# The first batch's front of a 16-batch chain: transposed on TensorE instead of by DMA, in slots written out by hand

## The chip, the cores and the metric

The kernel runs on one core of one Trainium2 chip. The metric is the device time of one execution in microseconds, as the median of several runs; all numbers of the trace come from one profiled execution.

## What is computed

The input `x` has 16 batches of 512 x 512. Each goes through four residual steps:

```
x = x + stencil(x; zX, zY, zR)      # zX*lap_x + zY*lap_y + zR*x*(1-x), one gate of each kind per batch
x = x + adapter1(x)                 # LN(x + relu(x Wd + bd) Wu + bu) * g + b, weights picked by an id per batch
x = x + adapter2(x)                 # the same form, another table of weights, another id per batch
x = x + scan(x)                     # over the 16 batches in order:
      h   = LN(gelu(x_l W1 + b1)) * g1 + be1          # 512 -> 2048
      phi = LN(h W2 + b2) * g2 + be2                  # 2048 -> 512
      s   = (1 - a_l) s + a_l phi                     # a_l = sigmoid(alpha_l)
      every 4th l:  s = LN(gelu([s, s of 2 before] Wt + bt)) * gt + bet
```

All products are made to f32 accuracy from f16 halves: a value is split in a high and a low f16 part, and three of the four products are summed.

## The kernel before

A batch is cut in four row tiles of 128 rows (index j or r). The left side of each product must be transposed, so a tile is copied to its high f16 half (ScalarE, into `hl`), its low half is formed (VectorE, L771), and a DMA transposition issued by SP (L431) writes both halves into `ft` (for adapter 1, t = 0, and adapter 2, t = 1) or `x3t` (for the hidden layer, t = 2). That is the event `T, t, m, j` for batch m.

The hidden layer has four blocks of 512 columns for each row tile, so 256 blocks in all. The program is written as slots: slot g holds block g of x W1 (`up_block`, L1021), block g - 3 of h W2 (`down_block`, L1035), and a list of events, `SLOT[g]`. Every engine walks through the slots in order and does its part of each event, and waits on counting semaphores for the others; within a slot the order on an engine is that of its loop. Slots -9 to -1 come ahead of the first block. The events that matter here:

- `LP`, `L0`: the stencil of a row tile ("lap"). For batch 0 VectorE does nearly all of it (`first_lap`, L938 to L942). For later batches POOL does the sums (`lap`: x, lh, lh, la at L511), ScalarE one scaled copy and VectorE two instructions (la, x).
- `CW`, `UA`, `UB`: an adapter's weights and bias rows are split in halves. `LR`, `LU`, `LV` are SP's loads of them.
- `D`: the product into the bottleneck of 128 (L1002), then relu and high half on ScalarE and the low half `zs` on VectorE. `U`: the product back (L1072, L1074), then y, the mean and the variance and the norm on VectorE, with the root (`rstd`, two small instructions on `tiny`) on POOL between, and `xr` as its result.
- `XG`: POOL adds the norm's shift to the residual row.
- `W1`: a quarter of W1 (1 MB) is split: ScalarE the high half, VectorE the low.
- `CS`, `CA`, `CB`, `CM`: the column sums of W2, weighted with g1 and be1, as f32 products (L1050), their spreading to all partitions by two products (L1056), and the rows formed from them. `CE` (VectorE) and `CG`, `CP` (ScalarE, POOL) scale and centre W2's 16 chunks, `LH`, `LO` split them.
- `SA`, `PA`, `PB`: statistics and norm of a finished row tile of the hidden layer and the state's update.

Batch 0 has its row tiles staggered by the table `FRONT`: a row tile's D, U and T follow each other in slots -8 to 5. Later batches are placed by `place_front`, some 13 to 16 slots ahead of their first block, and their stencil by `place_lap`. The gates (zX, zY, zR, alpha) are loaded to all 128 partitions by four DMAs (L753), the first three quarters of W1 and the first of W2 right behind them on ScalarE's queue. SP issues the load of batch 0 first and the two id vectors behind it.

Of the kernel before, what the change touches and what calls it, by code (L numbers as in the profile page):

```python
# [72 lines left out]


FRONT = (
    dict(l=-8, t0=-7, d0=-6, u0=-5, t1=-4, d1=-3, u1=-2, t2=-1),
    dict(l=-7, t0=-5, d0=-4, u0=-3, t1=-2, d1=-1, u1=0, t2=1),
    dict(l=-5, t0=-3, d0=-2, u0=-1, t1=0, d1=1, u1=2, t2=3),
    dict(l=-3, t0=-1, d0=0, u0=1, t1=2, d1=3, u1=4, t2=5),
)  # L80


def place_first():
    for j, f in enumerate(FRONT):
        SLOT[f["l"] - 1].append(("LP", 0, j))
        SLOT[f["l"]].append(("L0", 0, j))
        SLOT[f["t0"]].extend([("T", 0, 0, j), ("XG", 0, 0, j)])
        SLOT[f["t1"]].append(("T", 1, 0, j))
        SLOT[f["t1"] + 1].append(("XG", 1, 0, j))
        SLOT[f["t2"]].append(("T", 2, 0, j))  # L90
        SLOT[f["u0"]].append(("U", 0, 0, j))
        SLOT[f["u1"]].append(("U", 1, 0, j))
    for j, f in enumerate(FRONT):
        SLOT[f["d0"]].append(("D", 0, 0, j))
        SLOT[f["d1"]].append(("D", 1, 0, j))
# [49 lines left out]
for _c, _events in {  # L145
    -8: [("CW", 0), ("W2L", 1)], -7: [("W1", 0), ("UA", 0), ("W2L", 2)],
    -6: [("UB", 0), ("W1", 1), ("LR", 1), ("W1L", 3), ("W2L", 3), ("BG",)],
    -5: [("CW", 1), ("LU", 1)] + [("CS", c) for c in range(4)],
    -4: [("UA", 1), ("W1", 2), ("B1",)] + [("CS", c) for c in range(4, 9)],
    -3: [("UB", 1), ("LV", 1), ("LR", 2)] + [("CS", c) for c in range(9, 14)],  # L150
    -2: [("W1", 3), ("CA",)],
    -1: [("CM",)] + [("CG", c) for c in range(8, 12)] + [("CE", c) for c in range(4)] + [("CP", c) for c in range(8, 12)] + [("LH", 0)],
    0: [("LO", 0)] + [("CG", c) for c in range(12, 16)] + [("CE", c) for c in range(4, 8)] + [("CP", c) for c in range(12, 16)] + [("LH", 1)],
    1: [("LO", 1), ("LH", 2)], 2: [("LO", 2), ("LH", 3), ("SI",)], 3: [("LO", 3)],
    5: [("SB",)],
    9: [("WTL", 0)], 11: [("WT", 0)], 12: [("WTL", 1)], 15: [("WT", 1)], 16: [("B2L",)], 18: [("B2",)],
}.items():
    SLOT[_c].extend(_events)
# [969 lines left out]
```

## Time and profile before

| | us |
|---|---|
| median of 3 runs | 1843.94 |
| lowest, highest | 1839.62, 1847.74 |
| the profiled execution | 1844.96 |
| its span in the trace | 1842.4 |
| TensorE busy | 1706.4 (93%) |
| VectorE busy | 1343.8 (73%) |
| POOL busy | 823.9 (45%) |
| ScalarE busy | 792.3 (43%) |
| granted TensorE clock, mean | 0.981 |

An engine's busy time counts its instructions alone, and matmuls are pipelined, so that a busy TensorE is not TensorE at its peak. The shares are means over the whole span: what happens ahead of the first block and what happens in the middle have different limits, and each is read in a stretch of its own.

### The profile page before, as it was taken

The page shows a single profiled execution, that of the slowest core. Times are in us where ns is not written, and L with a number is a line of the kernel's source. Part 1 is how long each engine was busy: PE and PEld are TensorE (multiplying, and loading weights), DVE is VectorE, ACT ScalarE, POOL GpSimd, SP SyncE. Part 2 cuts the span into 40 slices and gives each one's busy share as a digit, 9 for nine tenths or more (in the row PEclk, how much of TensorE's full clock was granted, in tenths as well). Part 3 has the DMA queues.
Part 4 walks back from the last instruction along what each step waited for, and adds up shares of the span by engine and source line. Part 5 has one row for each costly group of instructions (what it writes and reads, how often), then busy time and mean ns, then how long its engine had stood idle before and what let it go on. Part 6 is the DMA issues. An engine that isn't in the chain of part 4 may idle for free.

```text
span 1842.4 us, 25553 instructions
## 1 busy us (share of the span) xinstructions
PE 1706.4 (93%) x7805; PEld 761.4 (41%) x7805; DVE 1343.8 (73%) x2036; ACT 792.3 (43%) x1780; POOL 823.9 (45%) x1068
## 2 busy tenths in 40 slices
PE   1648879999999999999999999999999999999997
PEld 0213334444444444444444444444444444444443
DVE  4787668878776877878776787878778687877433
ACT  2344434443444444444444444444444344444331
POOL 2274345545444545545444454545444354543112
PEclk9779989999999999999999999999999999999999
DMA  8326655665645565565646356475646446555422
GB/s 286 86 62 133 143 117 107 125 127 107 136 101 132 101 125 125 105 140 116 147 94 148 82 104 139 107 156 113 144 98 123 96 104 148 113 112 101 80 56 52
DMA packets 563988, 216.22 MB, mean 117 GB/s; under 512 B 516328, under 2 KB 532744, under 8 KB 561162
## 3 DMA queue, kind: packets, MB, share of 16 engines
q1 hardware_dynamic: 560732, 207.23, 53.9%
q10 hardware_dynamic: 3120, 7.37, 1.1%
q8 instruction: 62, 1.02, 0.2%
q14 instruction: 74, 0.61, 0.1%
HBM read 71.91 MB, written 16.78 MB: 48 GB/s over the span
## 4 chain that ended last, share of the span: by engine, by line
PE 41%; DVE 21%; POOL 12%; issue 11%; DMA 7%; SPq 4%; ACT 3%; DVEq 0%; POOLq 0%; ACTq 0%
PE phi L1035 16%; PE hp L1021 15%; DMA late<-late 5%; DVE late L771 4%; POOL tiny L511 4%; PE fp L1092 4%; DVE tiny L806 3%; POOL lh L511 3%; DVE y L771 3%; DVE xr L771 2%; POOL x L511 2%; DVE hl L771 2%; PE fp L1002 2%; POOL la L511 2%; PE fp L1074 2%
## 5 line engine op out<-in xcount | busy, mean ns | idle before, releaser
L1021 PE MATMUL hp<-w1s,x3t 128*128 128x512 f16 x3072 | 713.5, 382 | 34.1 <-DVE late L771 32.6
L1035 PE MATMUL phi<-w2s,late 128*128 128x512 f16 x3072 | 705.7, 380 | 0.0
L511 POOL TENSOR_TENSOR tiny<-tiny 128x1 f32<-128x1 f32 x544 | 263.9, 485 | 739.3 <-DVE tiny L775 511.4
L1021 PEld LDWEIGHTS hp<-w1s,x3t 128*128 128x128 f16 x3072 | 300.2, 98 | 409.0 <-DVE late L771 40.4
L1035 PEld LDWEIGHTS phi<-w2s,late 128*128 128x128 f16 x3072 | 301.0, 98 | 363.9 <-issue 2.9
L639 ACT ACTIVATE hp<-hp 128x512 f32<-128x512 f32 x256 | 148.8, 581 | 365.5 <-PE hp L1023 364.2
L631 ACT ACTIVATE hl<-xr 128x512 f16<-128x512 f32 x128 | 80.5, 629 | 378.8 <-DVE xr L771 365.3
L771 DVE SCALAR_TENSOR_TENSOR late<-hp,late 128x512 f16<-128x512 f32 x256 | 174.5, 682 | 69.8 <-ACT late L645 69.5
L771 DVE SCALAR_TENSOR_TENSOR xr<-y,tiny,xr 128x512 f32<-128x512 f32 x128 | 172.8, 1350 | 69.2 <-POOL tiny L511 69.2
L631 ACT ACTIVATE late<-hp 128x512 f16<-128x512 f32 x256 | 153.0, 598 | 85.3 <-DMA late<-late 78.1
L645 ACT ACTIVATE late<-hp 128x512 f16<-128x512 f32 x256 | 151.4, 591 | 0.0
L511 POOL TENSOR_TENSOR xr<-xr,late 128x512 f32<-128x512 f32 x52 | 66.0, 1270 | 181.0 <-DVE late L771 163.2
L771 DVE SCALAR_TENSOR_TENSOR la<-x,coef,la 128x512 f32<-128x512 f32 x64 | 56.0, 875 | 106.2 <-POOL la L511 106.1
L771 DVE SCALAR_TENSOR_TENSOR y<-fp,xr 128x512 f32<-128x512 f32 x128 | 87.6, 684 | 44.4 <-PE fp L1074 44.1
L1002 PE MATMUL fp<-ft,ws 128*128 128x512 f16 (+1 forms) x396 | 83.8, 362 | 35.5 <-DMA ft<-hl 35.5
L511 POOL TENSOR_TENSOR lh<-xin 128x510 f32<-128x510 f32 x120 | 110.8, 942 | 0.0
L771 DVE SCALAR_TENSOR_TENSOR hl<-xr,hl 128x512 f16<-128x512 f32 x128 | 97.1, 758 | 15.7 <-ACT hl L631 8.3
L511 POOL TENSOR_TENSOR xr<-x,vec 128x512 f32<-128x512 f32 x64 | 88.2, 1379 | 45.0 <-DMA vec<-in_L_cond_ln_b 26.7
L1074 PE MATMUL fp<-ws,zs 128*128 128x512 f16 x372 | 103.6, 388 | 0.0
L771 DVE SCALAR_TENSOR_TENSOR y<-y,tiny,vec 128x512 f32<-128x512 f32 x124 | 96.5, 778 | 4.8 <-DVE tiny L775 0.4
L1023 PE MATMUL hp<-b1r,ones 128*128 128x512 f16 x256 | 97.3, 380 | 0.0
L806 DVE BATCH_NORM_STATS2 tiny<-y 128x6 f32<-128x512 f32 x128 | 88.9, 695 | 4.4
(122 smaller groups left out, 1658.0 us busy)
## 6 DMA issues: line engine op xcount, KB each, us to landing
xin<-in_x SPq DMA_DIRECT2D x16, 1024.0 KB
out<-xr SPq DMA_DIRECT2D x48, 256.0 KB, 3.0
wraw<-in_L_cond_W SPq DMA_DIRECT2D x32, 256.0 KB, 3.1
xin<-in_x SPq DMA_DIRECT2D x32, 252.0 KB
wraw<-in_L_cond_down_w SPq DMA_DIRECT2D x16, 256.0 KB, 2.9
wraw<-in_L_cond_up_w SPq DMA_DIRECT2D x16, 256.0 KB, 3.6
vec<-in_L_cond_ln_g SPq DMA_DIRECT2D x16, 256.0 KB, 3.8
vec<-in_L_cond_ln_b SPq DMA_DIRECT2D x16, 256.0 KB, 4.5
```

The source lines that it names most:

```text
L511: pool.tensor_tensor(out_, a, b, op).then_inc(done, 1)
L631: act.activation(out_, in_, ACT.Copy, scale=scale).then_inc(done, 1)
L639: act.activation(h, h, ACT.Gelu, scale=1.0 / WS, accum_out=hst[:, n % 2, 0, fc:fc + 1])\
L645: act.activation(hs[:, b, 1], h, ACT.Square, accum_out=hst[:, n % 2, 1, fc:fc + 1]).then_inc(sq_done, 1)
L771: dve.scalar_tensor_tensor(out_, a, sc, b, op0, op1).then_inc(done, 1)
L806: dve.bn_stats(bn, y[:, :]).then_inc(bnf_done, 1)
L1002: last = pe.matmul(out_, lhs(u, a), rhs(v, b), start=(q == 0 and t == 0), stop=(q == n - 1 and t == 2))
L1021: pe.matmul(h, x3t[:, u, k, j * P:(j + 1) * P], w1s[:, v, k, cols], start=(k == 0 and u == 0 and v == 0), stop=False)
L1023: pe.matmul(h, ones[:, 0], b1r[:, cols], start=False, stop=True).then_inc(w1_done, 1)
L1035: last = pe.matmul(phi[:, n % 2], ht[:, q % 4, u, k], w2s[:, v, NT * fc + k], start=(fc == 0 and k == 0 and t == 0), stop=(fc == FB - 1 an ...
L1074: last = pe.matmul(bank, zs[:, u, j * P:(j + 1) * P], ws_of(w)[:, v, 1], start=False, stop=(u == 1))
L1092: last = pe.matmul(fp[:, 3], left, wts[:, v, NT * h + k], start=False, stop=(h == 0 and k == NT - 1 and t == 2))
```

## The change

Batch 0 leaves the DMA transposition. A new event `X, t, j` has TensorE transpose a row tile by four products with an identity matrix (now 128 x 128) into one PSUM bank; ScalarE copies the bank to the high half at its place in `ft` or `x3t`, and VectorE forms the low half there (event `XL`). The table `FRONT` goes; all events of slots -9 to 7 are written out by hand. PSUM banks of the adapters rotate over four for batch 0 and over three later.

The gates are loaded as one row of 64 numbers, spread to all partitions by a product with a row of ones, and copied by VectorE. SP issues the ids ahead of batch 0, the second adapter's `vec` in its first list, and the four rows (`rows`) in slot -4. ScalarE issues W1's three quarters behind its part of the first lap. b1 is loaded and split in two halves. The places of W2's first two quarters are exchanged, and the column sums' copy goes from VectorE to ScalarE. Batch 1's and 2's fronts are placed later by up to three slots, and batch 1's and 2's laps in other slots.

```diff
-FIRST = {1: (1, 2, 3, 4), 2: (-3, -2, 0, 1)}
+FIRST = {1: (2, 3, 4, 5), 2: (0, 1, 2, 3)}
 def place_front(m):
-    b += 2 * (m == 1)
+    b += (0, 3, 1)[m] if m < 3 else 0
...
     at(8, ("LV", 2 * m + 1), ("LU", 2 * m + 1), ("CW", 2 * m + 1))
+    b = 16 * (m - 1) + ((0, 2, 1)[m] if m < 3 else 0)
     at(9, ("UA", 2 * m + 1))
...
-    for r, c in enumerate((15, 16, 17, 18) if m == 1 else (7, 8, 14, 15)):
+    for r, c in enumerate({1: (16, 17, 18, 19), 2: (14, 15, 16, 17)}.get(m, (7, 8, 14, 15))):
...
+    -8: [("WL", 0), ("WL", 1), ("WL", 2), ("W2L", 0)],
+    -7: [("L0", 0, 0), ("CW", 0), ("LP", 0, 1), ("UA", 0)],
+    -6: [("UB", 0)],
+    -5: [("X", 0, 0), ("XL", 0, 0), ("L0", 0, 1), ("D", 0, 0, 0), ("XG", 0, 0, 0), ("WH", 0), ("LP", 0, 2),
+         ("LR", 1), ("LU", 1), ("W2L", 1)],
...
+    -1: [("XG", 1, 0, 1), ("W1", 3), ("X", 2, 0), ("XL", 2, 0), ("L0", 0, 3), ("U", 1, 0, 1)] + chunks("CS", 9, 13),
+    0: [("X", 2, 1), ("U", 0, 0, 2), ("X", 0, 3)] + chunks("CS", 13, 16) + [("CA",), ("LX", 1)],
+    1: [("XG", 0, 0, 3), ("XL", 2, 1), ("XL", 0, 3), ("CB",), ("X", 1, 2), ("D", 0, 0, 3), ("CM",)],
+    2: [("XG", 1, 0, 2), ("XL", 1, 2), ("U", 0, 0, 3), ("D", 1, 0, 2), ("LH", 0)] + chunks("CE", 0, 4)
+       + chunks("CG", 8, 12) + chunks("CP", 8, 12),
...
+    4: [("XG", 1, 0, 3), ("XL", 1, 3), ("X", 2, 2), ("LO", 1), ("D", 1, 0, 3), ("LH", 2)],
...
+                if e[0] == "X":
+                    t, j = e[1:]
+                    if t == 0:
+                        pe.wait_ge(l0x, j + 1)
+                    else:
+                        pe.wait_ge(xn_done, UP[t - 1, 0, j] + 1)
+                    bank = take(e)
+                    for k in range(NT):
+                        last = pe.transpose(bank[:, k * P:(k + 1) * P], turn_src(t, 0, j)[:, k * P:(k + 1) * P], ident)
+                    last.then_inc(tr_done, 1)
...
+                    copy(cross_dst(t, j, 0), cross_bank(t, j), xhi_done)
...
+                    stt(cross_dst(t, j, 1), cross_bank(t, j), 1.0, cross_dst(t, j, 0), ALU.mult, ALU.subtract, xlo_done)
...
-                act.dma_start(cin[:, n], spread(t).to_broadcast([P, L])).then_inc(s_cin, 16)
-            for k in range(NT - 1):
-                act.dma_start(w1_raw[k], w1[k * P:(k + 1) * P, :]).then_inc(s_w1ld[k], 16)
-            load_w2(0)
+                act.dma_start(cinr[:, n * L:(n + 1) * L], spread(t)).then_inc(s_cin, 16)
...
+            pe.matmul(hp[:, 1, 0:4 * L], ident[0:1, 0:1].to_broadcast([1, P]), cinr[:, :], start=True, stop=True)\
+                .then_inc(s_cinp, 1)
```

The order of the instructions shows what moves. First TensorE, at the very start of the program (`ft` is the transposed tile, `x1` the stencil's result, `xr` a norm's, `cinr` the gates' row). Before:

```order
L1002 MATMUL fp<-ft,ws 128x128 x12
L1043 MATMUL fp<-ident,brow 128x32
L1072 MATMUL fp<-ubs,ones 128x512
L1074 MATMUL fp<-ws,zs 128x512 x3
L1050 MATMUL phi<-late,bg1 2x512 x4
```

Now:

```order
L1144 MATMUL hp<-cinr,ident 128x64
L1085 MATMUL fp<-ident,x1 128x128 x4
L1032 MATMUL fp<-ft,ws 128x128 x12
L1085 MATMUL fp<-ident,x1 128x128 x4
L1118 MATMUL fp<-ubs,ones 128x512
L1120 MATMUL fp<-ws,zs 128x512 x3
L1032 MATMUL fp<-ft,ws 128x128 x12
L1076 MATMUL hp<-ident,brow 128x32
L1085 MATMUL fp<-ident,xr 128x128 x4
```

The gates' product stands first, and the transpositions of row tile 0 and 1 stand between D and U in TensorE's own order.

Next TensorE around block 0 (`hp<-w1s,x3t`); `phi<-..,bg1` are column sums, `phi<-late,ident` and `fp<-late,ident` their spreading. Before:

```order
L1056 MATMUL phi<-late,ident 128x512
L1056 MATMUL fp<-late,ident 128x512
L1072 MATMUL fp<-ubs,ones 128x512
L1074 MATMUL fp<-ws,zs 128x512 x3
L1002 MATMUL fp<-ft,late 128x128 x12
L1021 MATMUL hp<-w1s,x3t 128x512 x12
```

Now:

```order
L1093 MATMUL phi<-wts,bg1 2x512
L1085 MATMUL fp<-ident,xr 128x128 x4
L1118 MATMUL fp<-late,ones 128x512
L1120 MATMUL fp<-late,zs 128x512 x3
L1093 MATMUL phi<-wts,bg1 2x512 x4
L1054 MATMUL hp<-w1s,x3t 128x512 x12
L1056 MATMUL hp<-b1r,ones 128x512
L1085 MATMUL fp<-ident,xr 128x128 x4
```

Five column sums (the last of them the first row), the transposition for x3t, U and four more column sums now stand ahead of block 0, and a transposition right behind it; the spreading comes after block 1.

Last POOL in slots -1 to 3 (`wts<-wts,rows` is the centring of W2, `tiny` the root of a norm, x1 to la a lap of batch 1). Before:

```order
L511 TENSOR_TENSOR la<-la,xin 128x512
L511 TENSOR_TENSOR wts<-wts,rows 128x512 x4
L511 TENSOR_TENSOR tiny<-tiny 128x1 x2
L511 TENSOR_TENSOR x1<-xin 128x512
L511 TENSOR_TENSOR lh<-xin 128x510
L511 TENSOR_TENSOR lh<-xin 128x2
L511 TENSOR_TENSOR la<-la,xin 128x512
L511 TENSOR_TENSOR wts<-wts,rows 128x512 x4
L511 TENSOR_TENSOR xr<-xr,late 128x512
```

Now, in slots 2 and 3:

```order
L524 TENSOR_TENSOR tiny<-tiny 128x1 x2
L524 TENSOR_TENSOR wts<-wts,rows 128x512 x4
L524 TENSOR_TENSOR x1<-xin 128x512
L524 TENSOR_TENSOR lh<-xin 128x510
L524 TENSOR_TENSOR lh<-xin 128x2
L524 TENSOR_TENSOR la<-la,xin 128x512
L524 TENSOR_TENSOR tiny<-tiny 128x1 x2
L524 TENSOR_TENSOR wts<-wts,rows 128x512 x4
```

The two groups of centrings stood behind the laps of row tiles 0 and 1 of batch 1; now they stand ahead of the laps of row tiles 2 and 3, each behind the root of a norm of batch 0.

## Rows read from the trace of the kernel before

**Rows 1.** Stretches of the span: busy us (count) of each engine, granted clock, DMA share, GB/s

```profile
core 0: us, PE busy (x) PEld busy (x) DVE busy (x) ACT busy (x) POOL busy (x), PEclk, DMA share, GB/s
0.00:12.30 12.30, 0.00 (x0) 0.00 (x0) 0.94 (x7) 1.70 (x3) 4.88 (x20) 1.00 0.70 253
12.30:87.50 75.20, 31.89 (x113) 10.91 (x113) 49.26 (x66) 22.70 (x33) 12.88 (x12) 0.88 0.62 183
87.50:149.70 62.20, 31.92 (x142) 13.84 (x143) 53.66 (x58) 33.02 (x58) 41.83 (x34) 0.76 0.32 69
149.70:259.70 110.00, 93.05 (x407) 40.32 (x406) 79.58 (x117) 42.88 (x92) 50.98 (x63) 0.94 0.59 122
259.70:420.00 160.30, 155.75 (x711) 69.34 (x710) 120.82 (x184) 74.12 (x170) 78.46 (x98) 0.99 0.62 129
```

**Rows 2.** Chain of waits, 0 to 260 us: start, us, what

```profile
4.02 6.42 DMA ids<-in_itok_B
...
24.00 11.38 DMA ft<-hl
...
201.54 3.40 DMA tiny<-in_L_cond_b
```

**Rows 3.** Timeline of TensorE, 0 to 260 us: start, us, instruction

```profile
35.46 1.44 PE L1002 MATMUL fp<-ft,ws 128*128 128x128 f16 x12 [35.46 <-DMA ft<-hl]
36.83 0.31 PE L1043 MATMUL fp<-ident,brow 32*128 32x32 f32 x1
41.97 0.61 PE L1072 MATMUL fp<-ubs,ones 128*128 128x512 f16 x1 [4.83 <-DVE zs L771]
...
43.79 4.68 PE L1050 MATMUL phi<-late,bg 128*2 128x512 f32 x8
...
78.08 2.07 PE L1056 MATMUL phi<-late,ident 2*128 2x512 f32 x2 [5.45 <-DVE late L847]
...
87.54 4.15 PE L1021 MATMUL hp<-w1s,x3t 128*128 128x512 f16 x12 [1.47 <-DMA x3t<-hl]
```

**Rows 4.** Timeline of VectorE, 0 to 170 us

```profile
12.37 0.69 DVE L938 TENSOR_TENSOR x<-xin 128x512 f32<-128x512 f32 x1
...
15.15 0.75 DVE L771 SCALAR_TENSOR_TENSOR x<-lh,coef,la 128x512 f32<-128x512 f32 x1
...
45.88 0.68 DVE L771 SCALAR_TENSOR_TENSOR y<-fp,xr 128x512 f32<-128x512 f32 x1
...
48.83 0.75 DVE L771 SCALAR_TENSOR_TENSOR xr<-y,tiny,xr 128x512 f32<-128x512 f32 x1 [0.51 <-POOL tiny L511]
...
143.00 0.75 DVE L771 SCALAR_TENSOR_TENSOR x<-lh,coef,la 128x512 f32<-128x512 f32 x1
...
157.21 0.68 DVE L771 SCALAR_TENSOR_TENSOR late<-hp,late 128x512 f16<-128x512 f32 x1
```

**Rows 5.** VectorE's groups by form, 0 to 160 us: count, busy us, mean ns, idle before

```profile
L771 DVE SCALAR_TENSOR_TENSOR xr<-y,tiny,xr 128x512 f32<-128x512 f32 x8 | 10.7, 1332 | 8.1 <-POOL tiny L511 8.1
...
L771 DVE SCALAR_TENSOR_TENSOR hl<-x,hl 128x512 f16<-128x512 f32 x8 | 5.4, 680 | 7.4 <-ACT hl L631 7.4
L771 DVE SCALAR_TENSOR_TENSOR y<-fp,xr 128x512 f32<-128x512 f32 x8 | 5.4, 679 | 0.0
L771 DVE SCALAR_TENSOR_TENSOR w1s<-xr,w1s 128x2048 f16<-128x2048 f32 x2 | 4.6, 2288 | 3.1 <-ACT w1s L631 3.1
...
L771 DVE SCALAR_TENSOR_TENSOR zs<-fp,zs 128x128 f16<-128x128 f32 x8 | 2.2, 280 | 0.0
...
L771 DVE SCALAR_TENSOR_TENSOR late<-wraw,late 128x1024 f16<-128x1024 f32 x1 | 1.2, 1218 | 0.0
```

**Rows 6.** Timeline of POOL, 0 to 170 us

```profile
114.34 7.88 POOL L511 TENSOR_TENSOR wts<-wts,rows 128x512 f32<-128x512 f32 x4
...
124.66 1.26 POOL L511 TENSOR_TENSOR x<-xin 128x512 f32<-128x512 f32 x1
...
127.92 1.72 POOL L511 TENSOR_TENSOR la<-la,xin 128x512 f32<-128x512 f32 x1
135.10 1.14 POOL L511 TENSOR_TENSOR tiny<-tiny 128x1 f32<-128x1 f32 x2 [5.47 <-DVE tiny L775]
```

More of the change, by code:

```diff
@@ L70, in place_front @@
         at(10, ("LR", 2 * m + 2))
[L75 to L95, printed above, removed]
 def place_lap(m):
@@ L144 @@
     place_mix(_n)
[L145 to L158, printed above, removed]
+for _c, _event in {9: ("WTL", 0), 11: ("WT", 0), 12: ("WTL", 1), 15: ("WT", 1), 16: ("B2L",), 18: ("B2",)}.items():
+    SLOT[_c].append(_event)
 def find(kinds):
@@ L169 @@
 SHIFT = {e[1:]: i for i, e in enumerate(find(("XG",)))}
-BANK_USE = find(("D", "U"))
-BANK = {e: i % 3 for i, e in enumerate(BANK_USE)}
+CROSS = {e[1:]: i for i, e in enumerate(find("X"))}
+BANK, LAST_IN = {}, {}
+_users = {}
+for _i, _e in enumerate(find(("D", "U", "X"))):
+    BANK[_e] = _i % (4 if _e[0] == "X" or _e[2] == 0 else 3)
+    LAST_IN[_e] = _users.get(BANK[_e])
+    _users[BANK[_e]] = _e
 def down_of(y, m, j):
@@ L319, in wait_turn, with wait_vec, cross_dst, cross_bank @@
                 eng.wait_ge(xt_ld[(i - 1) % 2], 16 * ((i - 1) // 2 + 1))
+        def wait_vec(eng, w):
+            if w == 1:
+                eng.wait_ge(vec1_ld, 32)
+            else:
+                eng.wait_ge(vec_ld, max(w, 1) * 32)
+        def cross_dst(t, j, u):
+            return (ft if t < 2 else x3t)[:, u, :, j * P:(j + 1) * P]
+        def cross_bank(t, j):
+            return fp[:, BANK["X", t, j]].rearrange("p (k q) -> p k q", k=NT)
         def rows_of(ap):
@@ L447, in event @@
                     load_up(e[1])
+                if e[0] == "RW":
+                    for n, t in enumerate((b2, g2, be2, gt)):
+                        sp.dma_start(rows[:, n], spread(t).to_broadcast([P, D])).then_inc(s_rows, 16)
                 if e[0] == "W1L":
@@ L490, in _ @@
                 sp.dma_start(brow[16 * n:16 * n + 16], t.rearrange("(c p) -> c p", p=P)).then_inc(s_brow, 16)
-            sp.dma_start(b1_raw, spread(b1).to_broadcast([2, F])).then_inc(s_b1ld, 16)
-            for n, t in enumerate((b2, g2, be2, gt)):
-                sp.dma_start(rows[:, n], spread(t).to_broadcast([P, D])).then_inc(s_rows, 16)
+            for n in range(2):
+                sp.dma_start(b1_raw[n], spread(b1[n * F // 2:(n + 1) * F // 2]).to_broadcast([2, F // 2]))\
+                    .then_inc(s_b1ld, 16)
+            load_vec(1)
             for g in sorted(SLOT):
@@ L850, in event @@
                     dve.wait_ge(s_rows, 4 * 16)
-                    dve.tensor_tensor(crow, phi[:, 1], crow, ALU.add).then_inc(s_cs, 1)
-                    dve.tensor_scalar(mean, fp[:, 3], 1.0 / F, None, ALU.mult).then_inc(s_cs, 1)
+                    dve.tensor_tensor(crow, phi[:, 0], crow, ALU.add).then_inc(s_cs, 1)
+                    dve.tensor_scalar(mean, phi[:, 1], 1.0 / F, None, ALU.mult).then_inc(s_cs, 1)
                 if e[0] == "B1":
-                    dve.wait_ge(s_b1m, 1)
-                    stt(b1r[0:2], b1_raw, WS, b1r[0:2], ALU.mult, ALU.subtract, s_b1)
+                    for n in range(2):
+                        dve.wait_ge(s_b1m, n + 1)
+                        half = b1r[0:2, n * F // 2:(n + 1) * F // 2]
+                        stt(half, b1_raw[n], WS, half, ALU.mult, ALU.subtract, s_b1)
+                if e[0] == "XL":
+                    t, j = e[1:]
+                    dve.wait_ge(xhi_done, CROSS[t, j] + 1)
+                    stt(cross_dst(t, j, 1), cross_bank(t, j), 1.0, cross_dst(t, j, 0), ALU.mult, ALU.subtract, xlo_done)
                 if e[0] == "CE":
@@ L1054, in event @@
                     pe.wait_ge(s_cs, 1)
-                    for n, bank in enumerate((phi[:, 1], fp[:, 3])):
+                    for n, bank in enumerate((phi[:, 0], phi[:, 1])):
                         mm = pe.matmul(bank, ident[0:2, n:n + 1].to_broadcast([2, P]), sums, start=True, stop=True)
@@ L1060, in event @@
                     w, cols, src = 2 * m + y_, tile_cols(j), ft_of(y_, m)
-                    for i in range(NT) if j is None else (j,):
-                        wait_turn(pe, y_, m, i)
+                    if m == 0:
+                        pe.wait_ge(xlo_done, CROSS[y_, j] + 1)
+                    else:
+                        for i in range(NT):
+                            wait_turn(pe, y_, m, i)
                     pe.wait_ge(wc_lo, w + 1)
```

115 lines of the change are left out of this document (73 added, 42 removed).

## The prediction

> **What bounds the kernel now.** I read the stretches first. After 259.7 us TensorE is busy for 155.75 of 160.3 us: from there the products of the hidden layer set the pace, and the change does not touch them. The loss lies ahead of that. Until 12.3 us nothing is computed; from 12.3 to 87.5 VectorE works for 49.3 of 75.2 us and TensorE for 31.9; from 87.5 to 149.7 VectorE is busy for 53.66 of 62.2 us and POOL for 41.83; from 149.7 to 259.7 TensorE still lacks 17 of 110 us [rows 1]. The first block of the hidden layer starts at the boundary 87.5, block 5 at 149.7, block 19 at 259.7. So the question is only how much earlier block 19 starts; what follows moves as a whole.
>
> The chain of waits says why the front is slow: the two id vectors, issued behind the first batch's load, land after 6.42 us, the weights that they choose come only then, and the first transposition by DMA, behind 1 MB loads on the same engines, takes 11.38 [rows 2]. TensorE's first useful product is at 35.46 [rows 3]. VectorE has done its first lap (the stencil) from 12.37 to 15.9 and then waits for these [rows 4].
>
> **The change, in five steps.** All sums are made in the profiled execution (1844.96 us, span 1842.4); the median of the runs is 1843.94, 0.06% below it.
>
> *Start.* The first lap waits for the gates, which lie behind four broadcasts of 8 KB that share the DMA engines with 3 MB of weights. Now one row of 64 numbers is loaded and a product spreads it; the weights W1 are issued only after the batch has landed. The lap cannot start before the batch's 1.54 MB are there. At the 253 GB/s of the first stretch [rows 1] that is 6.1 us after an issue at 1.5 to 2, so 8; the latest is the old 12.4. I take 9, near the early end, as fewer bytes compete. The chosen weights land right behind, near 11, and the VectorE queue can run on from there.
>
> *First lap to block 0.* VectorE's queue from its first lap to the low half of x3t's first column holds three laps (3.5 each), four low halves of W1 (2.29 each), b1's two halves (together as wide as one of these, 2.3), two adapter weights (1.22 each) and two bias rows (0.7), six low halves of transposed tiles (0.68 each), five small low halves (0.28 each) and three norms, from y at 45.88 to the end of xr at 49.58, 3.7 each [rows 4, 5]; two of the norms cost 1 more, as POOL works beside them. Sum 10.5 + 9.2 + 2.3 + 3.8 + 4.1 + 1.4 + 13.1 = 44. To this I add 5 of waiting (scaled copies of W1 and the second adapter that come late on ScalarE, and the transposition of x3t's first column, which stands on TensorE behind five f32 sums). So 9 + 44 + 5 = 58. Then TensorE has U (1.8, from 41.97 to the next row's 43.79) and four sums at 1.17 (eight rows in 4.68) before block 0 [rows 3]: 58 + 1.8 + 4.7 = 64.5, taken as 64. These prices are from the stage itself, whose granted clock was 0.88 on average, a mixture of the two levels 1.2 and 2.4 GHz [rows 1]. Before: 87.5. **Gain 23.5.**
>
> The new operation is the transposition, four f32 products of 128 columns in one bank. From below: four f16 products of that width at 0.12 (twelve in 1.44), 0.5 us. From above: an f32 product of 512 columns, 1.17. The nearest row is the 32 x 32 f32 transposition, 0.31, four of them 1.2 [rows 3]; I take 1.2. It replaces a DMA that costs 1.3 of issue and 3 to 11 of flight, but then ScalarE and VectorE read it from PSUM as they read the rows before, so no VectorE work is saved. The Trainium skill ("TensorE: Matmul & The Clock Gate", Part 4) gives about 275 ns in a kernel for a 128 x 128 transposition in bf16, 1.1 us for four as an estimate; by it the sum is the same within a microsecond.
>
> *Block 0 to the end of batch 1's stencil.* Here the change gives something back. Its POOL order has the first rstd of row tile 3 ahead of four centrings of W2 and a lap, and then the same again. On TensorE block 0 (4.4), X, U, X, three sums, block 1 (3.2), the two products that spread the sums (2.07 each), X and D make 22, to 86; U and the norm's mean bring 96. From there it is one chain: rstd 1.15, four centrings 7.88, the lap's POOL part from 124.66 to 129.64 (5.0), in sum 14; VectorE's half of the lap and the next mean 3; 14 again; the last half lap 1.5 [rows 6]. That ends at 129. Before, the same instruction ends at 143.7 (143.00 plus 0.75) [rows 4]. **Gain here 15**, 8.5 given back: before, the first centrings run while VectorE still has work of its own.
>
> *To block 5's low half.* Before it stands at 157.21 [rows 4], 13.5 later. Now the queue between holds two low halves, a turn, adapter weights, one x3t column, a third of W2, a norm and a low half: 0.3 + 0.7 + 0.65 + 1.2 + 0.65 + 2.3 + 3.7 + 0.7 = 10.2, as W2's last part and SA come behind it. So 139. **Gain 18.**
>
> *To block 19.* Before: 102.5 us. Two laps of batch 2 leave slots 8 and 9, where eight norms of batch 1 run, for slots 17 and 18, where no norm is. A lap beside POOL costs VectorE 3.4 and up to 1.2 of waiting, 9 for two. At most the 17 that TensorE lacks could be won, at least nothing. I take 10, less 1: D of adapter 2 now has its last turned tile and its weights one slot ahead of it where there were two. The wait for the bias rows in slot 11, a landing of 3.40 with ScalarE and VectorE behind it [rows 2], only moves by one slot. So 93 and block 19 at 232. **Gain 27 in sum**, and 1845 - 27 = **1818 us**.
>
> **A rule against it.** VectorE's xr<-y,tiny,xr takes 1332 ns on average until 160 us, nearly twice the 0.75 of a quiet place, while y<-fp,xr stays at 679 [rows 4, 5]. The Trainium skill ("GPSIMD Engine Reference", section 8) says that GpSimd shares its SBUF interfaces with VectorE and disturbs instructions there with two SBUF inputs; one input from PSUM would escape, and the rows agree. The change presses the same POOL work into a shorter stretch. If every such instruction between block 0 and block 5 were slow (eight centrings, eight half laps, three parts of W2, some 0.8 more each for half of them, 1.1 for W2), 8 to 12 more would be lost; that is in the range.
>
> **The rivals.**
> - *POOL and the late slots keep the gain small.* The chain of centrings runs with the longer prices (CP beside VectorE, laps waiting), and slots 6 to 19 give nothing: 23.5 - 8.5 - 3 = 12, so 1833. For it: POOL is already at 67% from 87.5 to 149.7, and laps of batch 2 now stand together in slots 15 to 18. Against it: POOL waits for VectorE's means for much of that stretch.
> - *VectorE hardly waits.* All its work until 149.7 is 103.9 us [rows 1]; started at 9 without a pause, the same place comes at 113, 37 earlier, and with the 5 of the late slots 42: 1803. Against it: each norm has a wait for POOL of about 0.5, and TensorE's f32 sums lie between.
> - *Nothing comes of it.* The front is earlier, but batch 2's front, later by one to three slots, makes block 32 or the blocks from 16 wait until the old time: 1841. Against it: x3t for batch 2 is turned in slot 29 for block 32, three slots of some 6 us.
> - *Slower: TensorE waits inside its own order.* Transpositions by DMA stood on a queue; now six of them stand on TensorE between blocks 0 and 6, each waiting for the norm before it, with the hidden layer's blocks behind. If VectorE in turn always waits for the U behind them, a slot is block 4.4 + X 1.2 + two copies 1.5 + D 1.4 + relu and low half 1.2 + U 1.8 + norm 4 = 15.5, where slots 0 to 4 now take 12.4 each. It decides against the change if this holds for eight slots: block 8 then starts at 64 + 124 = 188, where it stood near 149.7 + 3 x 7.9 = 173 (14 slots in 110 us, [rows 1]): 15 later, 1860. Against it: VectorE's own work in these slots is 10 and more, which covers most of it.
>
> **How the numbers follow.** A measurement tells a change of about 0.5%, 9 us, from none. Forecast (1818, between 1810 and 1826): 0.50. Little gain (1826 to 1836): 0.22. VectorE without waits (1800 to 1810): 0.18. Nothing comes of it: 0.06. Slower: 0.04. The range 1800 to 1836 takes in the forecast and both neighbours, and leaves out the last two and the ends of the others. Faster is all of the first three: 0.90; same 0.06; slower 0.04.
>
> **What would show it.** The first lap near 9, block 0 near 64, the low half of block 5 near 139 and block 19 near 232; no DMA transposition before slot 0; POOL's two groups of centrings with the rstd ahead of each and VectorE waiting for la behind them; four transposition rows in about 1.2 us. Wrong would be: block 0 after 75 (TensorE's sums or late loads of W1 hold it), X over 2 us, or a new gap on TensorE at blocks 12 or 32.

## The result, and the profile after

| | before | after |
|---|---|---|
| median of 10 runs, us | 1843.81 | 1837.88 |
| lowest, highest | 1839.62, 1848.94 | 1835.17, 1840.64 |
| span of the profiled execution | 1842.4 | 1836.7 |
| granted TensorE clock, mean | 0.981 | 0.979 |

The ratio is 0.9966 with an interval of 0.9957 to 0.9975: 6 us faster, where 27 were forecast and the range ended 8 us faster. It is a gain of 0.3%, less than the 0.5% that the prediction took as the least that a measurement tells from no change.

The stretches of the kernel after, cut at the places that answer to those of [rows 1]: block 0, block 5, block 19, and a place some 180 us on.

```profile
core 0: us, PE busy (x) PEld busy (x) DVE busy (x) ACT busy (x) POOL busy (x), PEclk, DMA share, GB/s
...
12.30:62.20 49.90, 32.35 (x127) 13.82 (x127) 43.08 (x55) 21.71 (x31) 9.86 (x11) 0.93 0.63 227
62.20:118.60 56.40, 36.79 (x168) 16.62 (x168) 44.65 (x53) 30.94 (x57) 40.70 (x35) 0.82 0.27 61
118.60:234.70 116.10, 96.84 (x415) 41.95 (x414) 84.69 (x121) 43.41 (x90) 45.98 (x59) 0.90 0.51 116
234.70:414.00 179.30, 159.25 (x712) 69.88 (x712) 126.42 (x190) 76.65 (x175) 83.30 (x103) 0.95 0.55 120
```

Up to block 0 the kernel now takes 62.2 us instead of 87.5, and from there to block 5 another 56.4 instead of 62.2: 31 us are won by then. From block 5 to block 19 it takes 116.1 instead of 110, and in the last stretch, where the prediction saw TensorE at work without a break, it stands still for 20 of 179 us; before it stood still for 4.6 of 160.3. The lead is made in the front, as forecast, and given back behind it.

VectorE's timeline of the kernel after, first lap to block 5's low half, and TensorE's up to block 0 (start, us, instruction, idle before and its releaser):

```profile
9.05 0.69 DVE L969 TENSOR_TENSOR x<-xin 128x512 f32<-128x512 f32 x1 [0.56 <-DMA xin<-in_x]
...
118.39 1.73 DVE L799 SCALAR_TENSOR_TENSOR la<-x,coef,la 128x512 f32<-128x512 f32 x1 [4.75 <-POOL la L524]
120.16 0.75 DVE L799 SCALAR_TENSOR_TENSOR x<-lh,coef,la 128x512 f32<-128x512 f32 x1
...
129.85 0.68 DVE L799 SCALAR_TENSOR_TENSOR late<-hp,late 128x512 f16<-128x512 f32 x1
```

```profile
12.64 1.11 PE L1085 MATMUL fp<-ident,x 128*128 128x128 f32 x4 [5.39 <-DVE x L799]
...
57.25 0.66 PE L1085 MATMUL fp<-ident,xr 128*128 128x128 f32 x4
...
58.70 3.60 PE L1093 MATMUL phi<-wts,bg 128*2 128x512 f32 x8
62.23 2.76 PE L1054 MATMUL hp<-w1s,x3t 128*128 128x512 f16 x12
```

The first lap starts at 9.05 (before 12.37), block 0 at 62.23 (87.54), the stencil of batch 1 ends at 120.9 (143.75), block 5's low half starts at 129.85 (157.21) [rows 3, 4].

Then TensorE stops twice, in slots 12 and 20. Its timeline there:

```profile
170.61 2.75 PE L1054 MATMUL hp<-w1s,x3t 128*128 128x512 f16 x12
173.20 0.38 PE L1056 MATMUL hp<-b1r,ones 128*128 128x512 f16 x1
182.43 4.83 PE L1032 MATMUL fp<-ft,ws 128*128 128x512 f16 x12 [8.85 <-DVE ws L799]
...
242.08 2.75 PE L1054 MATMUL hp<-w1s,x3t 128*128 128x512 f16 x12 [1.77 <-DVE late L799]
244.66 0.38 PE L1056 MATMUL hp<-b1r,ones 128*128 128x512 f16 x1
256.12 5.28 PE L1032 MATMUL fp<-ft,ws 128*128 128x512 f16 x12 [11.08 <-DMA ft<-hl]
```

Both are the product D of a whole batch into an adapter's bottleneck, batch 1's second adapter and batch 2's first. Each waits 9 to 11 us, and its twelve products then take 4.83 and 5.28 us where the twelve of a block take 2.75. In the kernel before, the same D of slot 12 follows its block without a gap:

```profile
202.91 0.38 PE L1023 MATMUL hp<-b1r,ones 128*128 128x512 f16 x1
203.13 2.75 PE L1002 MATMUL fp<-ft,ws 128*128 128x512 f16 x12
```

The wait in slot 12 ends with `ws`, the split of the adapter's weights on VectorE. ScalarE's and VectorE's timelines there, and SP's:

```profile
170.00 1.06 ACT L649 ACTIVATE ws<-wraw 128x1024 f16<-128x1024 f32 x1
175.60 0.72 ACT L649 ACTIVATE ubs<-ubr,tiny 4x512 f16<-4x512 f32 x1 [4.54 <-DMA tiny<-in_L_cond_b]
176.23 1.89 ACT L649 ACTIVATE wts<-late 128x2048 f16<-128x2048 f32 x1
```

```profile
178.15 2.29 DVE L799 SCALAR_TENSOR_TENSOR wts<-late,wts 128x2048 f16<-128x2048 f32 x1 [7.66 <-ACT wts L649]
180.36 0.68 DVE L799 SCALAR_TENSOR_TENSOR late<-hp,late 128x512 f16<-128x512 f32 x1
180.96 1.22 DVE L799 SCALAR_TENSOR_TENSOR ws<-wraw,ws 128x1024 f16<-128x1024 f32 x1
```

```profile
173.55 0.36 SPq L413 DMA_DIRECT2D tiny<-in_L_cond_b  x1
```

ScalarE has its half of the weights at 171.1. VectorE's half starts ten us behind that, though nothing that it reads is missing: in its order the split stands behind the low half of the tail's weights `wts`, that waits for ScalarE's half of them, and ScalarE stands in front of the bias rows (`ubs`), whose load SP issued at 173.55 and which landed at 175.6. The change put load, split and bias rows of this adapter all in slot 11, where the tail's weights are; before, load and split were in slot 10.

The wait in slot 20 ends with a transposition by DMA. SP's queue there, and a row of ScalarE:

```profile
236.75 0.36 SPq L413 DMA_DIRECT2D tiny<-in_L_cond_down_b  x1
240.77 2.44 SPq L384 DMA_DIRECT2D xin<-in_x  x7
...
243.72 1.49 SPq L447 DMA_TRANSPOSE late<-late  x1
245.31 3.71 SPq L440 DMA_TRANSPOSE x3t<-hl  x1
249.12 1.26 SPq L440 DMA_TRANSPOSE ft<-hl  x1
250.47 1.29 SPq L447 DMA_TRANSPOSE late<-late  x1
252.60 1.24 SPq L440 DMA_TRANSPOSE ft<-hl  x1
```

```profile
251.22 0.63 ACT L649 ACTIVATE hl<-x 128x512 f16<-128x512 f32 x1 [11.08 <-DMA x3t<-hl]
```

SP issues nothing from 237.1 to 240.8: it stands in front of batch 3's input (seven DMAs, slot 17), which may be loaded only when the last stencil tile of batch 2 has left `xin`. The change moved those tiles to slots 14 to 17. They end at 240.7, the input is issued, and the transpositions are queued behind it. D needs two of them, the last two of its four tiles: the one at 249.12, and the one at 252.60, whose high half ScalarE copies only at 251.22, as it waits 11.08 us for the transposition into x3t to leave the buffer `hl`.

### The profile page after: what moved, and what is told of

The parts are those of the page before. It is cut to its first block, busy times and chain, and to the rows that moved or that the text cites. A ratio compares the mean times of both kernels' runs of the same rounds, so it can differ in the third digit from the quotient of the medians.

```text
span 1836.7 us, 25635 instructions
## 1 busy us (share of the span) xinstructions
PE 1721.0 (94%) x7855; PEld 770.2 (42%) x7855; DVE 1340.9 (73%) x2037; ACT 793.5 (43%) x1782; POOL 820.5 (45%) x1068
## 4 chain that ended last, share of the span: by engine, by line
PE 45%; DVE 21%; POOL 12%; issue 10%; DMA 5%; SPq 4%; ACT 2%; DVEq 0%; POOLq 0%; ACTq 0%
PE phi L1068 17%; PE hp L1054 17%; DVE late L799 4%; POOL tiny L524 4%; PE fp L1138 4%; PE fp L1032 3%; DMA late<-late 3%; DVE tiny L834 3%; POOL lh L524 3%; DVE y L799 3%; DVE xr L799 2%; POOL x L524 2%; POOL la L524 2%; DVE hl L799 2%; PE fp L1120 2%
## 5 line engine op out<-in xcount | busy, mean ns | idle before, releaser
L649 ACT ACTIVATE hl<-xr 128x512 f16<-128x512 f32 x120 | 75.5, 629 | 327.0 <-DVE xr L799 314.2
L1032 PE MATMUL fp<-ft,ws 128*128 128x512 f16 (+1 forms) x396 | 89.7, 382 | 23.2 <-DMA ft<-hl 11.1
L799 DVE SCALAR_TENSOR_TENSOR hl<-xr,hl 128x512 f16<-128x512 f32 x120 | 89.6, 747 | 14.3 <-ACT hl L649 7.2
```

Of the source, the lines that this page charges most:

```text
L649: act.activation(out_, in_, ACT.Copy, scale=scale).then_inc(done, 1)
L799: dve.scalar_tensor_tensor(out_, a, sc, b, op0, op1).then_inc(done, 1)
L1032: last = pe.matmul(out_, lhs(u, a), rhs(v, b), start=(q == 0 and t == 0), stop=(q == n - 1 and t == 2))
```

## The experiments

A block's last product adds the bias b1 (one row of `hp<-b1r` for each block). The table gives how many us earlier than in the kernel before it starts, in one profiled execution of each (before: 91.52, 152.27, 202.91, 213.07, 270.28, 281.89, 311.45 and 355.27), and the median (10 executions of the change, 4 of each other run) beside that of the kernel before, measured with it. Runs 1 to 5, 8, 9, 10 and 12 have the change's program up to block 0 and yet show 26.2 to 28.5 there: so 2 us between two rows of the table say nothing, while the steps within a row can be read.

| run | 0 | 5 | 12 | 13 | 20 | 21 | 26 | 33 | median, before; ratio (95%) |
|---|---|---|---|---|---|---|---|---|---|
| the change | 26.7 | 31.1 | 29.7 | 20.8 | 25.6 | 15.2 | 11.2 | 4.9 | 1837.88, 1843.81; 0.9966 (0.9957 to 0.9975) |
| 1 second adapter early | 26.5 | 30.8 | 29.5 | 31.6 | 36.5 | 27.4 | 21.7 | 17.1 | 1827.78, 1845.09; 0.9903 (0.9882 to 0.9924) |
| 2 batch 2 as before | 27.5 | 32.1 | 24.7 | 14.7 | 19.5 | 22.9 | 22.9 | 22.9 | 1824.53, 1845.09; 0.9900 (0.9880 to 0.9920) |
| 3 input 3 later | 26.7 | 31.2 | 29.9 | 21.0 | 25.9 | 25.4 | 21.4 | 14.8 | 1828.82, 1845.09; 0.9915 (0.9898 to 0.9933) |
| 4 = 1 and 2 | 28.4 | 32.4 | 24.8 | 26.7 | 29.9 | 31.0 | 31.0 | 31.0 | 1812.91, 1845.09; 0.9832 (0.9813 to 0.9850) |
| 5 fronts as before | 27.8 | 29.6 | 22.6 | 24.0 | 24.5 | 27.7 | 27.7 | 27.7 | 1819.81, 1844.35; 0.9865 (0.9844 to 0.9886) |
| 6 placement alone | -1.6 | 0.7 | 7.0 | -1.8 | 3.0 | -7.0 | -12.3 | -17.4 | 1863.28, 1844.35; 1.0102 (1.0085 to 1.0119) |
| 7 gates by DMA | 27.8 | 31.9 | 30.5 | 21.7 | 26.6 | 16.2 | 12.2 | 6.0 | 1837.20, 1844.35; 0.9956 (0.9940 to 0.9973) |
| 8 stencil in 11, 12 | 26.6 | 30.9 | 29.5 | 31.7 | 28.4 | 30.0 | 29.9 | 30.0 | 1812.81, 1844.35; 0.9824 (0.9808 to 0.9840) |
| 9 split early | 26.5 | 30.6 | 31.0 | 28.9 | 33.8 | 24.1 | 18.6 | 13.7 | 1829.39, 1845.83; 0.9904 (0.9887 to 0.9920) |
| 10 bias rows early | 26.2 | 30.4 | 30.7 | 26.4 | 31.3 | 21.0 | 17.0 | 10.5 | 1831.14, 1845.83; 0.9918 (0.9901 to 0.9934) |
| 11 transposed twice | 27.9 | 33.9 | 31.3 | 21.6 | 26.5 | 17.5 | 11.8 | 7.3 | 1838.15, 1845.83; 0.9958 (0.9942 to 0.9975) |
| 12 = 4, stencil first | 28.5 | 32.7 | 29.9 | 32.0 | 33.2 | 34.5 | 34.6 | 34.5 | 1808.40, 1845.83; 0.9795 (0.9779 to 0.9811) |

The first line is the question: 29.7 us ahead at block 12, and lost 8.9 from 12 to 13, 10.4 from 20 to 21, 4.0 from 21 to 26 and 6.3 from 26 to 33.

**1. The second adapter early.** In `place_front`:

```diff
-    at(8, ("LV", 2 * m + 1), ("LU", 2 * m + 1), ("CW", 2 * m + 1))
+    at(8, ("LV", 2 * m + 1))
+    at(8 - 3 * (m == 1), ("LU", 2 * m + 1))
+    at(8 - (m == 1), ("CW", 2 * m + 1))
```

> The changed kernel with batch 1's second adapter prepared earlier: its bias rows are loaded in slot 8 instead of 11, its weights split in slot 10 instead of 11. Theory (two waits that the later placement opened took the gain back): the wait of 8.85 us ahead of D(1,1) in slot 12 goes below 3 us, the product behind it runs near 2.75 us instead of 4.83, block 13 starts 8 to 11 us earlier than in the changed kernel; the wait in slot 20 stays near 11 us, and the time is 1827 to 1831 us. Rival (TensorE's and VectorE's work of slots 6 to 32 sets a pace that eats any lead): the wait shows up again within a few slots and the time stays at 1836 to 1839 us.

TensorE's timeline of this run in slot 12:

```profile
173.44 0.38 PE L1058 MATMUL hp<-b1r,ones 128*128 128x512 f16 x1
173.66 2.75 PE L1034 MATMUL fp<-ft,ws 128*128 128x512 f16 x12
```

The wait is gone, D takes 2.75 instead of 4.83, and block 13 is 10.8 us earlier than in the change. The wait in slot 20 stays (11.10). The 10 us reach the end of the run: 1827.78.

**9 and 10. The two halves of it.** Run 9 moves only CW (the split) to slot 10, run 10 only LU (the bias rows) to slot 8.

> The changed kernel with only the split of batch 1's second adapter weights moved, from slot 11 to slot 10; its bias rows stay in slot 11. Theory (on VectorE this split stands behind the low half of the tail's weights, which waits for ScalarE, which waits for the bias rows): the wait of 8.85 us ahead of D(1,1) falls below 3 us, but VectorE still waits some 7 us in slot 11 for ScalarE and part of this comes back at blocks 13 to 16; the time is 1828 to 1834 us. Rival (the bias rows' landing alone is what counts): the wait stays over 6 us, 1836 to 1839 us.

> The changed kernel with only the bias rows of batch 1's second adapter loaded in slot 8 instead of 11; the split of its weights stays in slot 11. Theory (both ends of the chain count, and the landing of the bias rows starts it): the chain on ScalarE and VectorE runs 4 to 5 us earlier, the wait ahead of D(1,1) falls from 8.85 to 3 to 5 us, and the time is 1831 to 1835 us. Rival (the place of the split behind the tail's weights is what counts): the wait stays over 7 us, 1836 to 1839 us.

```profile
179.90 4.45 PE L1055 MATMUL hp<-w1s,x3t 128*128 128x512 f16 x12 [2.42 <-DVE late L800]
```

```profile
177.22 4.44 PE L1034 MATMUL fp<-ft,ws 128*128 128x512 f16 x12 [4.65 <-DVE ws L801]
```

The first row is TensorE's timeline of run 9: D no longer waits, but the block after it does, since VectorE still waits for the tail's weights ahead of a low half. The second is that of run 10: D waits 4.65. Both ends of the chain count for block 13, and each edit alone leaves part: 28.9 and 26.4 there against 31.6 in run 1 and 20.8 in the change. Both medians are in their theories' ranges; the ratios (0.9904, 0.9918, and 0.9903 in run 1) lie too near each other to say the same of the time.

**2. Batch 2 as before.**

```diff
-FIRST = {1: (2, 3, 4, 5), 2: (0, 1, 2, 3)}
+FIRST = {1: (2, 3, 4, 5), 2: (-3, -2, 0, 1)}
-    b += (0, 3, 1)[m] if m < 3 else 0
+    b += 3 * (m == 1)
-    b = 16 * (m - 1) + ((0, 2, 1)[m] if m < 3 else 0)
+    b = 16 * (m - 1) + 2 * (m == 1)
-{1: (16, 17, 18, 19), 2: (14, 15, 16, 17)}.get(m, (7, 8, 14, 15))
+{1: (16, 17, 18, 19)}.get(m, (7, 8, 14, 15))
```

> The changed kernel with the third batch's front and stencil (batch 2) at the slots of the kernel before; batch 0 and batch 1 as changed. Theory (the later placement of batch 2 opened the wait of 11.08 us in slot 20 and the smaller losses at blocks 26 and 33): the wait in slot 20 is gone, blocks 26 and 33 lose nothing, the wait in slot 12 stays near 9 us, and the time is 1819 to 1826 us. Rival (batch 2 has to stand later once batch 0 is faster, since POOL's sums for it fall among the norms of batch 1): a wait of 5 us or more comes up in slots 7 to 14, block 19 starts later than 234.7 us, and the time is 1838 to 1846 us.

Nothing is lost behind block 20 any more: 22.9 at blocks 21, 26 and 33; the wait in slot 12 stays (10.45). The rival has a part of the truth, too: with two stencil tiles in slots 7 and 8 again, the lead at block 12 is 5.0 us smaller than in the change, as TensorE waits for a low half. Its row:

```profile
168.90 4.12 PE L1054 MATMUL hp<-w1s,x3t 128*128 128x512 f16 x12 [3.56 <-DVE late L799]
```

**3. Batch 3's input later.**

```diff
-        at(5 if m == 2 else 1, ("LX", m))
+        at({2: 5, 3: 4}.get(m, 1), ("LX", m))
```

> The changed kernel with one edit: batch 3's input is loaded in slot 20 instead of slot 17, so that SP does not stand in front of it until the last stencil tile of batch 2 is done. Theory (SP's queue, held by this load, delays the transpositions of slots 18 and 19 and so D(0,2) in slot 20): the wait of 11.08 us falls to 3 to 6 us, and the time is 1829 to 1833 us. Rival (the stencil of batch 2 itself comes too late on POOL): the wait stays above 9 us and the time within 1836 to 1839 us.

SP's queue and TensorE's timeline of this run:

```profile
236.93 1.42 SPq L447 DMA_TRANSPOSE late<-late  x1
238.45 1.27 SPq L440 DMA_TRANSPOSE x3t<-hl  x1
239.81 1.39 SPq L440 DMA_TRANSPOSE ft<-hl  x1
```

```profile
247.02 4.44 PE L1032 MATMUL fp<-ft,ws 128*128 128x512 f16 x12 [2.27 <-DMA ft<-hl]
```

One load in another slot, and the same transpositions are issued 7 to 9 us earlier; the wait falls to 2.27, below the 3 to 6 expected, and 9 us stay won at the end. So it was the queue, not the stencil itself, whose last tile is done at 240.4 here and at 240.7 in the change. The same x3t transposition also took 1.27 us on the queue instead of 3.71 behind the load (3.69 in the kernel before, behind the same load). The losses at blocks 26 and 33 remain.

**4. Both edits (1 and 2).**

> The first two of these edits together: batch 1's second adapter early, batch 2 as in the kernel before. Theory: the gain of 29.7 us that block 12 shows against the kernel before is kept up to block 33, and the time is 1812 to 1820 us. Rival (a pace set by the engines' work): block 33 gains no more than 10 us on the kernel before and the time is above 1830 us.

31.0 us at blocks 21, 26 and 33, after 32.4 at block 5: what run 2's wait takes by block 12 (24.8) comes back by block 21, the front's lead stands at the end, and the rival of a pace that eats every lead falls. It is 25 us faster than the change. Runs 1 and 4 differ in batch 2's placement alone. From block 5 to block 19 the lead grows by 5.0 with the later one (run 1: 30.8 to 35.8) and falls by 2.4 with the earlier (run 4: 32.4 to 30.0); from there to block 33 run 1 loses 18.7 and run 4 nothing. So the later placement wins some 7 us and then costs some 19.

**6. Placement alone.** The kernel before with the change's `FIRST`, the two offsets of `place_front` and the slots of `place_lap`, nothing else.

> The kernel before with nothing but the later placement of the fronts and stencils of batches 1 and 2. Theory (the placement costs by itself, through the waits in slots 12 and 20 and the losses at blocks 26 and 33): slower than the kernel before by 8 to 25 us, 1852 to 1869 us. Rival (these losses come only where batch 0 is early; behind a slow front there is room): 1838 to 1848 us.

```profile
205.86 4.03 PE L1003 MATMUL fp<-ft,ws 128*128 128x512 f16 x12 [9.54 <-DVE ws L772]
278.74 5.12 PE L1003 MATMUL fp<-ft,ws 128*128 128x512 f16 x12 [11.13 <-DMA ft<-hl]
```

The same two waits, in TensorE's timeline of a kernel with the old front: 9.54 and 11.13. They cost 8.8 and 10.0, with 5.3 and 5.1 behind, after 7 us that the later placement wins up to block 12; 19 us slower in all. So the waits don't come from the front's being early.

**5. The fronts of batches 1 and 2 as before.** As 2, but also batch 1's first adapter one slot earlier (`b += 2 * (m == 1)`, and the second offset left out), and with it the load and the split of its second adapter, in slot 10 again.

> The changed kernel with the fronts of batches 1 and 2 at the slots of the kernel before (batch 1's first adapter one slot earlier than in the change, its second adapter as in the kernel before); only batch 1's transpositions and stencil stay where the change has them, since they overwrite what batch 0 still uses. Theory (the one slot by which batch 1 moved back is what opened the wait in slot 12, and it wasn't needed by the written-out front): no wait over 4 us ahead of D(1,1), block 13 starts 25 us or more earlier than in the kernel before, and the time is 1812 to 1820 us. Rival (batch 0's own last adapter steps in slots 4 and 5 need the slot): a wait of 5 us or more for TensorE in slots 5 to 8 that the changed kernel lacks, and the time is 1822 to 1835 us.

```profile
127.38 4.27 PE L1031 MATMUL fp<-late,ws 128*128 128x512 f16 x12 [3.46 <-DMA late<-hl]
```

The time is at the upper end of the theory's range, the wait ahead of D(1,1) is gone, and block 13 has 24.0 where 25 or more were expected. One sentence of the theory was wrong: the slot was of use. TensorE now waits 3.46 for a transposition ahead of D(0,1). From block 0 to block 5 the lead grows by 1.8 here and by 4.0 to 4.6 in runs 1 to 4. At block 12 it is 22.6, and 24.7 in run 2, which differs in batch 1's slots alone; the rest of the way down from the change's 29.7 is run 2's wait, not this slot. Run 4, with batch 1's first adapter later and only its second adapter early, is 6 to 7 us faster; as its bias rows also come two slots earlier than here, not all of that is shown to be the slot's. The two halves of batch 1's shift pull in opposite ways: the first adapter's is worth 2 to 3 us, the second's costs the 9 of slot 12.

**7. Gates by DMA.**

```diff
-                act.dma_start(cinr[:, n * L:(n + 1) * L], spread(t)).then_inc(s_cin, 16)
+                act.dma_start(cin[:, n], spread(t).to_broadcast([P, L])).then_inc(s_cin, 16)
...
-            pe.matmul(hp[:, 1, 0:4 * L], ident[0:1, 0:1].to_broadcast([1, P]), cinr[:, :], start=True, stop=True)\
-                .then_inc(s_cinp, 1)
```

> The changed kernel with the gates loaded to all partitions by four DMAs as in the kernel before, without the product and the copy. Theory (the first lap waits for the gates, and block 0 for the first lap): the first lap starts 2.5 to 3.5 us later, block 0 by 2 to 3.5 us, and the time is 1839.5 to 1842 us. Rival (W1's quarters or the adapter's weights end last, and the gates are hidden): block 0 moves by less than 1 us and the time is 1836 to 1839 us.

The theory fell and the rival held: 1837.20. Rows of VectorE, of ScalarE and of TensorE in this run:

```profile
11.78 0.69 DVE L969 TENSOR_TENSOR x<-xin 128x512 f32<-128x512 f32 x1
```

```profile
30.29 1.06 ACT L649 ACTIVATE late<-wraw 128x1024 f16<-128x1024 f32 x1 [1.83 <-DMA wraw<-in_L_cond_W]
```

```profile
35.47 1.46 PE L1030 MATMUL fp<-ft,late 128*128 128x128 f16 x12 [3.19 <-DVE ft L799]
51.70 3.59 PE L1091 MATMUL phi<-late,bg 128*2 128x512 f32 x8
61.07 2.76 PE L1052 MATMUL hp<-w1s,x3t 128*128 128x512 f16 x12
```

The first lap is 2.7 us later, as expected. But the second adapter's weights, which both kernels wait for, are ready for ScalarE at 30.29 and, in the change, at 29.59: there 0.7 is left of the 2.7. That block 0 comes 1.16 earlier than in the change is not the edit's doing. Eight of the f32 column sums ahead of it take 3.59 here and 4.23 in the change, at a granted clock from 50 to 56 us of 1.00 and 0.70; runs 4 and 12, the change's program up to block 0, also had 1.00 there, their sums took 3.59 and 3.60, and block 0 starts at 60.53 and 60.37. Beside these, 61.07 is 0.5 to 0.7 later. The gates' product is worth no more than that at block 0, and nothing that the median shows.

**11. Each transposition twice.** `for k in list(range(NT)) * 2` around the products of `X`.

> The changed kernel with each transposition on TensorE done twice into the same bank (eight f32 products where there were four). Theory (three of them lie one behind the other on the path to block 0, and the rest stand between the first blocks on TensorE): each row of products doubles from 1.11 to about 2.0 us at the low level of the clock and from 0.6 to 1.1 at the high one, block 0 starts 2 to 4 us later and block 11 by 3 to 6; what is left at the end is 2 to 6 us, 1839 to 1844 us. Rival (TensorE waits there anyway): block 0 moves by less than 1.5 us and the time stays at 1836 to 1839 us.

TensorE's timeline of this run:

```profile
12.65 1.97 PE L1085 MATMUL fp<-ident,x 128*128 128x128 f32 x8 [5.57 <-DVE x L799]
...
34.87 1.46 PE L1032 MATMUL fp<-ft,late 128*128 128x128 f16 x12 [3.28 <-DVE ft L799]
51.23 3.60 PE L1093 MATMUL phi<-late,bg 128*2 128x512 f32 x8
61.02 2.76 PE L1054 MATMUL hp<-w1s,x3t 128*128 128x512 f16 x12
```

The prices doubled as expected, the path hardly noticed, and the rival held: 1838.15. At 34.87 TensorE is 0.11 later than in the change (34.76). Block 0 is 1.2 earlier, again with the sums at 3.60, and 0.5 to 0.65 later than in runs 4 and 12, where they took the same. TensorE waits for VectorE's low halves there, and they for the weights. What a transposition on TensorE costs has no part in the result.

**8. The stencil in free slots.** As 4, with batch 2's stencil tiles in slots (11, 12, 14, 15).

> Batch 1's second adapter early and batch 2's front as in the kernel before (as in the run that had both), with batch 2's first two stencil tiles in slots 11 and 12, which hold no norm of an adapter, instead of 7 and 8. Theory (in slots 7 and 8 POOL's sums delay batch 1's norms, which cost 5 us at block 11): the loss at block 11 is gone, and the time is 1806 to 1811 us. Rival (the sums only move the wait, to the transposition of batch 2 in slots 13 and 14 or to the weights of the tail in slot 11): 1812 to 1816 us.

The rival, at a place that it did not name: the loss at block 11 is gone (29.5 at block 12), and 5.3 are lost at block 15, where VectorE waits for POOL's `la` again (3.52 at 187.19). The time is that of run 4.

**12. The stencil ahead of the centring.** As 4; the centrings (`CP`) of slots 2 and 3 are appended to their slots behind batch 1's stencil.

> Batch 1's second adapter early and batch 2 as in the kernel before (as in the run that had both), and on POOL the stencil's sums of batch 1 ahead of the four centrings of W2 in slots 2 and 3. Theory (VectorE's wait of 4.75 us for la and batch 1's late stencil come from the centrings ahead): that wait goes, the stencil of batch 1 ends 4 to 8 us earlier, and block 8 starts 2 to 6 us earlier, 1806 to 1811 us. Rival (the centred rows of W2 are needed just as early, for the second half of W2 in block 2's and 3's product into phi): TensorE's waits for w2s grow by as much, 1812 to 1818 us.

POOL's timeline of this run (in the change the four centrings come first, at 89.16 and 106.89, and the stencil's sums behind them):

```profile
87.80 1.26 POOL L527 TENSOR_TENSOR x<-xin 128x512 f32<-128x512 f32 x1
...
91.07 3.32 POOL L527 TENSOR_TENSOR la<-la,xin 128x512 f32<-128x512 f32 x1
94.35 6.73 POOL L527 TENSOR_TENSOR wts<-wts,rows 128x512 f32<-128x512 f32 x4
```

VectorE's wait of 4.75 is gone, block 8 is 5.3 us earlier than in run 4, and TensorE's wait for the third quarter of W2 falls from 4.02 to 1.74, where the rival had it grow. At 1808.4 this is the fastest kernel here, 0.9795 of the kernel before. It is not free: VectorE's own four centrings, 3.14 us at 80.40, take 6.77 at 93.18, beside POOL's (5.52 in run 4, at 94.65). The Trainium skill ("GPSIMD Engine Reference", section 8) has GpSimd share its SBUF interfaces with VectorE and disturb instructions with two SBUF inputs; this pair of rows agrees.

## Why the prediction was wrong, by its steps

- *Start* (first lap at 9): 9.05. Right, and of little use: run 7 takes the 2.7 us back, and block 0 is 0.5 to 0.7 later than in runs with the same clock.
- *First lap to block 0* (64): 62.23. The sum of VectorE's queue held: the low half of x3t's first column, put at 58, stands at 58.57. The transposition, taken as 1.2, was 1.11 at the low level of the clock and 0.60 to 0.66 at the high one; run 11 shows that twice the price would not have changed the result. The last link was drawn wrong: the sum has U and four column sums follow that low half, while in the trace they run beside it, U from 57.74 and the sums from 58.70, and TensorE, without a wait since 49.56, ends last. That 64 came near is in part luck.
- *Block 0 to the end of the stencil* (129): 120.9, mis-sized by 8 us. The chain on POOL came as drawn: rstd 1.14, centrings 7.89 and 7.88, the stencil behind them, a wait of 4.75. Its start was put at 96 and was 88.05: the products between were priced at the low level (block 0 at 4.4 us; its twelve products took 2.76). Of the "8.5 given back" it was 2.5: block 0 was 25.3 us earlier, the end of the stencil 22.8.
- *To block 5's low half* (139): 129.85, by the same 8 us; the 10.2 between were 9.0.
- *To block 19* (93 us, at 232): this step failed. It took 104.9, at 234.74; that 232 came near is two misses against each other. "Less 1" for D of the second adapter, and "the wait for the bias rows in slot 11 only moves by one slot", stood for a wait of 8.85 and 2.1 of slower products. The wait was moved against an event that did not move, the tail's weights in slot 11, and in VectorE's order the split stands behind it. The 10 put on batch 2's laps were too high as well: its later placement is worth 7.4 from block 5 to block 19 (runs 1 and 4).
- *What follows moves as a whole*: this failed with the larger sum. The lead was 25 us at block 19 and 4.9 at block 33. The sum stopped one slot ahead of the first product that the later placement of batch 2 touches, D(0,2) in slot 20: 10.4 there by SP's order, and 10.3 up to block 33, where batch 2's norms, one slot later, run beside batch 3's stencil. That these ten come from batch 2's placement is shown by run 2, which loses none of them; which pair of instructions costs how much in them was not taken apart.
- *The rivals.* "Nothing comes of it" named the kind of place, and had a chance of 0.06; it was answered with the slack of a transposition for block 32, three slots, and not with SP's queue. "POOL and the late slots" (1833) is nearer in number than the forecast, but not by its mechanism: up to block 5 the lead was larger than forecast. The rule against it did not cost its 8 to 12 us there: the instruction xr<-y,tiny,xr does take 1.68 to 1.70 in six of eight rows up to 130 us, but the stretch from block 0 to block 5's low half took 67.6 us where 75 were summed. The slower rival did not come up: TensorE's waits in its own order in slots 2 to 5 (13.8 us in three) are within the 31 us won.

Of the signs named beforehand, "a new gap on TensorE at blocks 12 or 32" is the one that came, at blocks 12, 20, 26 and 33. With the placement undone where it costs, the front gives nearly the 27 us forecast in run 5 (24.5) and more in run 4 (32.2), each against the kernel before.

## What to carry to other kernels

A step that is moved by one slot must be held against the events that do not move with it: list, for each engine and for the DMA queue, what stands ahead of it in the new slot, and what that waits for. A load that waits for a buffer holds everything behind it on its queue, so where the buffer's last reader moves back, the load has to move as well. And a lead at one block is no lead at the end: follow the change to the last slot that it touches before saying that the rest moves as a whole.
